# Eight of sixteen recurrence slots moved from the joint stage into the projection stage, with the head variance and the first states placed earlier

## The diff under test

Eight slots of the recurrence are issued by `part_one`: slots 0 to 7 on VectorE stand among the last operations of the projection stage, their spreads stand between the matrix products of TensorE, and their `read_state` at the end of GpSimd's list. The joint stage keeps slots 8 to 15, in turns 1, 2, 4, 5, 7, 8, 10 and 11 (`LATER`), and all four gathers, in turns 0, 1, 8 and 14. The second half of the head outputs, their variance, its reciprocal and the root are computed at the end of the joint stage in place of the beginning of the next projection stage, and the heads are scaled before `finish(f)`. The initial states are centred before the last waits of the projection stage, and their first two copies on ScalarE stand right behind the decays, as do the copies of the values' middle part. Banks of PSUM are given out anew for this.

```diff
...
         KEY, XA, H1, TD1, TD2, VB, KB, RB, GTB, UB = (
-            (2, 3), (0, 1), (0, 1), 2, (3, 0), (1, 2), (3, 0), (1, 2), (3, 0), 1)
+            (2, 3), (0, 1), (0, 1), 2, (3, 0), (1, 2), (2, 3), (2, 3), (4, 5), 6)
         VAL, OTB, VAR, W1B, SPR, WOB, XB, FKB, FRB, FVB, HTB, QB = (
-            6, (4, 5), 7, (4, 5), 6, (4, 5), (6, 7), (4, 5), (6, 7), (4, 5), (6, 7), (4, 5))
+            6, (4, 5), 7, (4, 5), 7, (4, 5), (6, 7), (4, 5), (6, 7), (4, 5), (6, 7), (2, 3))
...
+
+        AHEAD = 2 * Q
+        LATER = {1: 8, 2: 9, 4: 10, 5: 11, 7: 12, 8: 13, 10: 14, 11: 15}
+        GATHERED = {0: 0, 1: 1, 8: 2, 14: 3}
...
                     finish(f)
                 if c is not None:
                     residual(c)
+                if a is not None:
+                    for n in range(AHEAD):
+                        read_state(a, n)
 
             def part_two(r, a):
 
                 for t in range(NST):
-                    if r is not None:
-                        read_state(r, t)
+                    if r is not None and t in LATER:
+                        read_state(r, LATER[t])
                     if a is not None:
                         less_max(a, t)
...
                     act.wait_ge(a_ew, a * 2 + h + 1)
                     eng.activation(wS[:, h, :, 1:L], ew[:, h, :, 0:L - 1], ACT.Exp, scale=-1.0).then_inc(a_w, 1)
 
+            def head_root(c):
+                act.wait_ge(d_vi, c + 1)
+                act.wait_ge(p_sp, c)
+                eng.activation(rg[:, :], vi[:, :], ACT.Sqrt).then_inc(a_sd, 1)
+
             def part_one(a, c, f):
 
-                if c is not None:
-                    half_out(c, 1)
...
-                if c is not None:
-                    act.wait_ge(d_vi, c + 1)
-                    act.wait_ge(p_sp, c)
-                    eng.activation(rg[:, :], vi[:, :], ACT.Sqrt).then_inc(a_sd, 1)
...
                     else:
                         value_parts(a)
                         decays(a)
+                    for h in range(2):
+                        act.wait_ge(d_lo, a * 2 + h + 1)
+                        eng.activation(part[1][:, h * T:(h + 1) * T], rest[:, h, :], ACT.Copy).then_inc(a_mid, 1)
+                    for k in range(2):
+                        first_states(a, k)
...
-                    for h in range(2):
-                        act.wait_ge(d_lo, a * 2 + h + 1)
-                        eng.activation(part[1][:, h * T:(h + 1) * T], rest[:, h, :], ACT.Copy).then_inc(a_mid, 1)
-                if f is not None:
-                    norm(2, f, x3, x3)
-                if a is not None:
                     act.wait_ge(d_a, a * NST)
                     act.wait_ge(d_z, a * 2)
                     copies(a, p_k, a_k, KB, kT)
+                if f is not None:
+                    norm(2, f, x3, x3)
...
-                    if r is not None and t == 9:
+                    if r is not None and t == 0:
+                        first_states(r, 2)
+                    if r is not None and t == 3:
                         half_out(r, 0)
-                    if r is not None and t in (6, 10):
-                        first_states(r, t // Q + 1)
+                        first_states(r, 3)
                     if a is not None:
                         exps(a, t)
...
+                if r is not None:
+                    half_out(r, 1)
                 if a is not None:
                     for t in range(NST - 2, NST):
                         probs(a, t)
+                if r is not None:
+                    head_root(r)
 
...
 
...
+            def head_variance(c):
+                dve.wait_ge(p_var, c + 1)
+                eng.tensor_scalar(vs[:, :], bank[VAR][:, 0:P], 1e-5, None, ADD).then_inc(d_vs, 1)
+                dve.wait_ge(d_vs, c + 1)
+                dve.wait_ge(a_sd, c)
+                eng.reciprocal(vi[:, :], vs[:, :]).then_inc(d_vi, 1)
+
+            def scaled_heads(c):
...
             def part_one(a, c, f):
...
+                if c is not None:
+                    scaled_heads(c)
                 if f is not None:
                     finish(f)
                 if a is not None:
...
+                    center_states(a)
                     next_moments(a + 1)
...
+                if c is not None:
+                    mixed(0)
+                if a is not None:
+                    dve.wait_ge(a_k, a * 2 + 2)
+                    recur(a, 0)
+                if c is not None:
+                    mixed(1)
+                if a is not None:
+                    recur(a, 1)
+                    recur(a, 2)
+                    bonus(0)
+                    recur(a, 3)
+                    bonus(1)
+                    recur(a, 4)
+                    gate(0)
+                    recur(a, 5)
+                    gate(1)
+                    recur(a, 6)
                     for h in range(2):
                         dve.wait_ge(p_us, a + 1)
                         dve.wait_ge(a_v, a * 2 + h + 1)
                         dve.wait_ge(q_lo, a * 2 + h + 1)
                         eng.tensor_tensor(uv[:, h, :], b(UB), vT[:, h, :, :].rearrange("p b l -> p (b l)"), MUL).then_inc(d_uv, 1)
-                    center_states(a)
+                    recur(a, 7)
 
             def part_two(r, a):
 
                 for t in range(NST):
                     if a is not None and t >= 4:
                         averages(a, t - 4)
-                    if r is not None:
-                        recur(r, t)
+                    if r is not None and t in LATER:
+                        recur(r, LATER[t])
                     if a is not None:
                         maxima(a, t)
                     if r is None and t == NST - 1:
...
-                    for t in range(NST - 4, NST):
+                    for t in range(NST - 4, NST - 1):
                         averages(a, t)
+                if r is not None:
+                    head_variance(r)
+                if a is not None:
+                    averages(a, NST - 1)
...
             def spread(g, t):
 
                 if t == 0:
-                    pe.wait_ge(d_g2, g * 2 + 2)
-                elif t == 1:
-                    pe.wait_ge(d_uv, g * 2 + 2)
-                else:
+                    pe.wait_ge(a_ew, g * 2 + 2)
+                    pe.wait_ge(a_v, g * 2 + 2)
+                elif t >= 2:
                     pe.wait_ge(d_a, g * NST + t - 1)
                 if t == 0:
...
+                        pe.wait_ge(d_t1, g * 2)
                     else:
                         pe.wait_ge(a_sq, g * 2 + 1)
                     mm(b(RO), C(C_PV), uv[:, jh, :], start=True, stop=False, skip_group_check=True)
...
             def scores(g, t, r):
                 bb, h = divmod(t, 2)
                 if t == 0:
-                    if r is not None:
-                        pe.wait_ge(d_uv, r * 2 + 2)
-                        pe.wait_ge(d_g2, r * 2 + 2)
...
                 m.then_inc(p_s, 1)
 
-            def turn_probs(g, t):
+            def turn_probs(g, t, r):
                 pe.wait_ge(a_ex, g * NST + t + 1)
+                if t == 0 and r is not None:
+                    pe.wait_ge(d_g2, r * 2 + 2)
...
-            def values(g, t):
+            def values(g, t, r):
                 bb, h = divmod(t, 2)
                 pe.wait_ge(a_pt, g * NST + t + 1)
                 if t == 0:
                     pe.wait_ge(d_V, g * 4 + 4)
+                    if r is not None:
+                        pe.wait_ge(d_uv, r * 2 + 2)
...
+
+            def head_variance(c):
+                pe.wait_ge(a_sq, c * 2 + 2)
+                for h in range(2):
+                    for t in range(NT):
+                        i = mm(bank[VAR][H * t:H * t + H, 0:P], Ct[:, C_AVG:C_AVG + H], sq[:, h, t * P:(t + 1) * P],
+                               start=(h == 0), stop=(h == 1))
+                i.then_inc(p_var, 1)
+
+            def spread_roots(c):
+                pe.wait_ge(a_sd, c + 1)
+                for t in range(NT):
+                    i = mm(bank[SPR][:, t * P:(t + 1) * P], C(C_SPR + t), rg[:, :], start=True, stop=True)
+                i.then_inc(p_sp, 1)
 
...
+                    spread_roots(c)
...
-                            i = mm(bank[VAR][H * t:H * t + H, 0:P], Ct[:, C_AVG:C_AVG + H], sq[:, h, t * P:(t + 1) * P],
-                                   start=(h == 0), stop=(h == 1))
-                    i.then_inc(p_var, 1)
                 if a is not None:
...
-                if c is not None:
-                    pe.wait_ge(a_sd, c + 1)
-                    pe.wait_ge(d_V, c * 4 + 4)
-                    for t in range(NT):
-                        i = mm(bank[SPR][:, t * P:(t + 1) * P], C(C_SPR + t), rg[:, :], start=True, stop=True)
-                    i.then_inc(p_sp, 1)
...
-                    pe.wait_ge(d_vs, c + 1)
+                    pe.wait_ge(d_V, c * 4 + 4)
                     turn(c, as_tokens(oc), XB, p_xT[1], a_xn[1])
...
```

(98 more changed lines are left out.)

12 lines of the change are left out of this document (removed).

## The computation

```python
def _block(x, state, ...):                      # recurrent block
    xa = _ln(x, ln1_w, ln1_b)
    sx = concat([state[:, 1:2] - xa[:, :1], xa[:, :-1] - xa[:, 1:]], 1)
    xxx = tanh((xa + sx * maa_x) @ maa_w1).reshape(b, l, 5, DM)
    xxx = einsum('blfd,fde->blfe', xxx, maa_w2)
    xk, xw, xv, xr, xg = xa + sx * (maa_stack + xxx)      # five mixes
    w = exp(-exp(time_decay + tanh(xw @ td_w1) @ td_w2))
    r, k, v = xr @ Wr.T, xk @ Wk.T, xv @ Wv.T
    g = silu(xg @ Wg.T)
    def step(s, rkvw):                          # over the 64 tokens, state 8x8 a head
        a = k_t[..., :, None] * v_t[..., None, :]
        out = einsum('bhi,bhij->bhj', r_t, u * a + s)
        return a + w_t[..., :, None] * s, out
    _, out = scan(step, s0, ...)
    og = (out - mean) / sqrt(var + 1e-05)       # per head
    x1 = x + ((og * gn_w + gn_b) * g) @ Wo.T
    xc = _ln(x1, ln2_w, ln2_b)                  # then the channel mix
    sx2 = shifted difference of xc
    rr = sigmoid((xc + sx2 * ffn_maa_r) @ Wfr.T)
    kk = square(relu((xc + sx2 * ffn_maa_k) @ Wfk.T))
    return x1 + rr * (kk @ Wfv.T)

def _gqa_forward(h, enc, mask, ...):            # cross attention, 32 heads, 8 KV heads
    q, k, v = h @ Wq + bq, enc @ Wk + bk, enc @ Wv + bv
    attn = softmax(q k' / sqrt(HD) + mask)
    x = (attn v) @ Wo + bo + h
    return layernorm(x) * gamma + beta
```

## Where the time went without the edit

| what | before |
|---|---|
| time, median of 3 | 620.12 us |
| the profiled execution, its time / span | 620.68 us / 618.9 us |
| PE, DVE, ACT, POOL busy in the span | 487.2, 411.7, 230.6, 244.4 us |
| L696 DVE scan of a slot, x64 | 1413 ns each, 90.5 us |
| L691 DVE product of a slot, x64 | 668 ns each |
| L345 POOL states times r, x64 | 1271 ns each |
| L725 and L730 DVE mask add and maximum, x64 each | 673 and 686 ns each |
| L351 POOL subtraction of the maximum, x64 | 1041 ns each |
| PE busy in tenths, 40 slices | 1797457799679889899688889799687886578973 |
| DVE busy in tenths, 40 slices | 3446995973389966883499948853799917426741 |

### One profiled run, no edit

The page is one execution under the profiler, slowest core; times in us unless marked ns, Lnnn a source line. Parts: engine busy times, 40 slices in busy tenths (PEclk is TensorE's granted clock), DMA queues, the critical chain, the costliest instruction groups (busy, mean ns, idle before and its releaser), DMA issues.

```text
span 618.9 us, 7090 instructions
## 1 busy us (share of the span) xinstructions
PE 487.2 (79%) x2168; PEld 301.9 (49%) x2168; DVE 411.7 (67%) x764; ACT 230.6 (37%) x405; POOL 244.4 (39%) x256
## 2 busy tenths in 40 slices
PE   1797457799679889899688889799687886578973
PEld 0232004436356566436356655455366664257972
DVE  3446995973389966883499948853799917426741
ACT  3033022345433446065423345172433432365531
POOL 1032552132256640248166630546366610254442
PEclk9979557799988998799899999799789987699986
DMA  9302000101000010002100011012000000000000
GB/s 325 129 1 51 1 5 30 38 1 51 0 1 1 1 57 1 34 19 68 34 2 1 1 56 34 0 41 78 0 0 0 0 17 34 1 34 1 1 2 34
DMA packets 9356, 18.30 MB, mean 30 GB/s; under 512 B 1328, under 2 KB 5744, under 8 KB 9328
## 3 DMA queue, kind: packets, MB, share of 16 engines
q1 hardware_dynamic: 8240, 14.56, 7.2%
q10 hardware_dynamic: 1088, 3.41, 1.5%
HBM read 12.72 MB, written 2.10 MB: 24 GB/s over the span
## 4 chain that ended last, share of the span: by engine, by line
PE 38%; issue 26%; DVE 15%; POOL 15%; ACT 3%; DMA 1%; POOLq 1%; SPq 0%; DVEq 0%; ACTq 0%
PE bank L926 15%; PE bank L936 11%; POOL xm L351 9%; POOL SA L345 4%; DVE SA L696 4%; PE bank L1128 3%; PE bank L1013 2%; PE bank L947 2%; DVE SA L691 2%; PE bank L919 1%; DMA rowt<-rows 1%; PE bank L1121 1%; DVE tj L676 1%; DVE xm L725 1%; ACT qd L585 1%
## 5 line engine op out<-in xcount | busy, mean ns | idle before, releaser
L345 POOL TENSOR_TENSOR SA<-SA,rT 128x512 f32<-128x512 f32 x64 | 81.3, 1271 | 111.8 <-DVE SA L696 111.8
L696 DVE TENSOR_TENSOR_SCAN SA<-wS,SA 128x512 f32<-128x512 f32 x64 | 90.5, 1413 | 2.5
L992 PE MATMUL bank<-kd,qd 128*128 128x256 f32 x256 | 75.3, 421 | 17.7 <-ACT qd L585 12.7
L1013 PE MATMUL bank<-Vd,xm 128*128 128x18 f32 x512 | 67.2, 265 | 27.2 <-DVE On L739 26.8
L464 ACT ACTIVATE xm<-xm 128x512 f32<-128x512 f32 x64 | 40.3, 630 | 124.3 <-POOL xm L351 124.3
L1013 PEld LDWEIGHTS bank<-Vd,xm 128*128 128x128 f32 x512 | 63.9, 195 | 45.6 <-issue 40.9
L351 POOL TENSOR_TENSOR xm<-xm,nmx 128x512 f32<-128x512 f32 x64 | 66.6, 1041 | 36.6 <-DVE nmx L730 35.2
L926 PE MATMUL bank<-xm,Wt 128*128 128x512 f32 (+1 forms) x144 | 67.6, 610 | 2.5 <-DVE tj L676 2.5
L329 POOL TENSOR_TENSOR xm<-tj,xs 128x512 f32<-128x512 f32 x24 | 27.7, 1176 | 104.6 <-DVE tj L676 82.7
L992 PEld LDWEIGHTS bank<-kd,qd 128*128 128x128 f32 x256 | 51.5, 209 | 30.6 <-ACT qd L585 18.1
L725 DVE TENSOR_TENSOR xm<-bank,mt 128x512 f32<-128x512 f32 x64 | 43.0, 673 | 25.8 <-PE bank L992 25.8
(11 more groups left out here) (126 smaller groups left out, 764.1 us busy)
## 6 DMA issues: line engine op xcount, KB each, us to landing
xt<-x SPq DMA_DIRECT2D x5, 512.0 KB, 3.4
ct<-ctxT SPq DMA_DIRECT2D x4, 512.0 KB, 3.2
hid<-x SPq DMA_DIRECT2D x4, 512.0 KB, 3.4
Wt<-wpack ACTq DMA_DIRECT2D x1, 1856.0 KB, 12.3
out<-x SPq DMA_DIRECT2D x3, 512.0 KB, 2.6
Wt<-wpack ACTq DMA_DIRECT2D x1, 1024.0 KB, 7.7
mt<-mask SPq DMA_DIRECT2D x8, 128.0 KB, 2.7
xn<-sx SPq DMA_DIRECT2D x8, 128.0 KB, 3.0
```

The source lines that it names most:

```text
L345: eng.tensor_tensor(at, at, rT[:, (t // Q) % 2, :, :], MUL).then_inc(q_pr, 1)
L696: eng.tensor_tensor_scan(at.rearrange(fl), wS[:, h, :, :].rearrange(fl), at.rearrange(fl), 0.0, MUL, ADD).then_inc(d_sc, 1)
L992: m = mm(bank[SCB[t % 2]][:, 256 * i:256 * i + 256], qd[:, h, bb, 2 * i:2 * i + 2, :].rearrange("p g l -> p (g l)"), kd[:, h, bb, :, :].re ...
L1013: m = mm(bank[OB][:, 18 * i:18 * i + 18], PTs[:, t % 2, 2 * i:2 * i + 2, :].rearrange("p k s -> p (k s)"), Vd[:, bb, 2 * h + i % 2, :, :]. ...
```

## Measured

Change in run time: -3.1%.

The changed kernel takes 601.54 us (median of 4 runs, 599.35 to 604.6) against 620.49 us for the kernel before on the same chips; the ratio is 0.9688, with a 95% interval of 0.9658 to 0.9717. The profiled execution took 599.35 us, its span is 597.5 us.

The account below looks back on a forecast made before the run. VectorE was taken to bound the joint stage. Per pair of stages -8.5 + 6 - 3 + 2 = -3.5 us, three times -10.5; first stage 2.5, last projection stage 4; sum -17 us: 603 us, 8 in 10 between 590 and 614.

Parts of the forecast that it names:

- main mechanism: Joint stage: VectorE, busy 52.87 of 57 us, bounds it; eight of 16 turns lose their recurrence, slots fill VectorE's projection-stage gap.
- joint stages, three: Joint stage: eight turns fall from 3.53 to 2.3 us, 9.8 us less, counted as 8.5 us per stage.
- later start of the attention, three: End of projection stage: old work of 7.5 us and eight slots of 16 to 19 us delay attention about 6 us.
- wait for the scaled heads, three projection stages: Projection stage: the early variance takes away TensorE's wait of 2.92 us, about 3 us per stage.
- end of the joint stage: TensorE waits about 2 us for ScalarE's second half before its last probabilities are turned.
- last stages: The last projection stage gives 4 us.
- first stage: Gives 2.5 us: its slots wait for parts of the values, so most of the recurrence alone stays.
- The reduction: Joint stage: 9.8 us counted as 8.5 us, since TensorE, busy 46.68 us, comes close to being the limit.
- slow scans, of 1.82 us: Projection stage: a VectorE scan meeting GpSimd's product takes 1.82 us against 1.22 us.
- The danger named: Projection stage: slots slowed by GpSimd and TensorE's in-order waits delay attention 12 us, joint stage gives 6: 628 us; slower 0.08.

## Looking back

### Why the prediction was right

The forecast was 603 us, 590 to 614 us; 601.54 us was measured. The main mechanism holds and is shown by runs, but several terms were mis-sized and their errors cancelled in part.

In what follows a slot is one product and one scan of the recurrence on VectorE; a joint stage runs one group's recurrence beside another's attention, and its length is taken from the first to the last addition of the attention's mask. This is the forecast's sum beside the profiled executions, in us (the difference of the two spans is 21.4 us, that of the medians 19 us):

| term | forecast | measured |
|---|---|---|
| joint stages, three | -25.5 | -31.6 |
| later start of the attention, three | +18 | +13.4 |
| wait for the scaled heads, three projection stages | -9 | -8.6 |
| end of the joint stage | +6 (three) | +9.0 (two; the third is in the last stages) |
| last stages | -4 | -3.9 |
| first stage | -2.5 | +0.3 |

The main cause of the gain is that the joint stage was bound by VectorE and eight of its sixteen products and scans now run where VectorE was mostly idle. A joint stage takes 42.7 us instead of 52.8 to 53.5 us, three times over, 31.6 us in all. With only a dummy product and scan put into each of the eight freed turns it took 53.3, 53.3 and 52.8 us again, although TensorE's spreads and GpSimd's products stayed outside and the gathers stayed early. With the eight slots moved and the heads' variance and root left where they were, the kernel took 598.69 us (ratio 0.9641), as fast as the full change within the intervals. The prediction gave this term 8.5 us a stage: 9.8 us from freed turns of 2.3 us instead of 3.53 us, held down because TensorE might become the limit; 10.1 to 10.7 us were measured. The seven freed turns between the two mask adds took 2.1 us each in the mean, and TensorE was busy 38.29 of 42.80 us, so its limit was near and not reached. The reduction was not needed.

The delay of the attention was forecast at 6 us and was 4.1 to 4.7 us. The forecast's picture of the stretch was good: VectorE's list, some 7.5 us of old work and eight slots of 16 to 19 us, was to run without a gap from the first channel-mix product to about 312 us, and this stretch took 26.4 us with VectorE busy for 25.85 us. What was off is the present start: the first mask add stood at 307.6 us in the kernel before, so that 312 us was 4.4 us later and not 6. What the forecast did not see is what the delay is made of. With GpSimd's products and residual add in that stretch cut to one column, the stretch took 21.9 us with all eight slots in it, against 21.7 us without any before: undisturbed, the slots fit into VectorE's idle time for nothing, and nearly the whole delay is contention with GpSimd. One scan took 3.03 us beside GpSimd's 2.35 us residual add and the product behind it, where 1.23 us is the undisturbed time; two more scans took 1.58 us each, and the two bonus products (of r, u and k) 1.68 and 1.69 us where 0.72 and 0.73 us is. The forecast had foreseen slow scans, of 1.82 us, and neither the one of 3.03 us nor the bonus products.

The removal of TensorE's wait for the scaled heads, ahead of the product with Wo, was forecast at 3 us per projection stage; 0.5, 5.0 and 3.1 us came, a mean of 2.9 us. These differences hold effects of the moved slots too. Set against the kernel that has the slots moved and the heads not, the heads' move took 1.8, 2.4 and 3.8 us off, a mean of 2.7 us.

The term that was furthest off for its size is the wait at the end of the joint stage, forecast at 2 us and measured at 4.5 us. TensorE waits 3.02 us for ScalarE's squares with the variance ahead of the next input's transposes, and ScalarE makes the root ahead of the next stage's inputs; the prediction counted the first of the two alone, and not in full. It also had no term for TensorE's clock, which was granted at 0.89 in these ends and at 1.00 before; the same instructions with the same wait of 3.02 us took 13.7 us at 1.00 at one end of the kernel with GpSimd's early work cut short, and 15.2 us at 0.89 in the full change, so of the 4.5 us about 3.0 us are the order of work and 1.5 us the clock. With the variance, the second half and the root placed behind what the next stage waits for (and VectorE's last averages ahead of the variance), this stretch was 11.0 us instead of 15.6 us, and the kernel took 594.0 us (ratio 0.9583, interval 0.9566 to 0.9600).

This longer end is why moving the heads on top of the slots brought nothing that can be measured. Against the kernel with the slots alone it costs 5.3 us at each of two ends, 10.6 us, and the three shorter projection stages give back 8.0 us. The heads' move by itself, without any slot, had brought about 10 us (612.08 us, ratio 0.9839), but with the variance and the second half in a later place than in the full change; of the 13 us by which the full change misses the sum of the two parts, the late placement brought back 6.5 to 7.5 us, and the rest is not explained by a run.

The first stage was forecast to give 2.5 us and lost 0.3 us. Its recurrence did end 2.0 us earlier (98.0 to 96.0 us), and 2.3 us went back at the end, where variance and root stand between the last scan and the next shift (6.1 us before, 8.4 us after). The last stages were forecast at 4 us and gave 3.6 + 0.3 = 3.9 us.

The danger named, that the slots delay the attention by 12 us, did not come: VectorE was busy 25.85 of the 26.40 us of that stretch, so TensorE's in-order waits hardly held it up.

### What to carry to other kernels

When one engine bounds a stage and is half idle in the stage ahead, work can be moved there cheaply; here it cost only what it collided with. So look at which other engine will read the same memory at that time, and not at the sum of durations alone. Two moves that each gain can together gain no more than the better one when the second puts a waiting instruction into an in-order list ahead of work that does not need it; try such a reduction behind what the next stage starts with, and check who waits for it there (here that gained about 7 us, although the first group's stage became 3.6 us longer). To prove what bounds a stage, put dummy work of the same size back on one engine alone, and read the dummies' own durations before the stage's.

### What the runs showed of the hardware

The length of a VectorE instruction beside GpSimd hung on where its inputs lie. Dummy products of the same [128 x 504] size, put into the freed turns of the joint stage, took 672 ns in the median with one input in PSUM and one in SBUF, also where GpSimd worked during the whole of them, and 1370 ns with both in SBUF. Two of the latter had no GpSimd instruction beside them and took 674 ns. A scan with both inputs in SBUF took 1.23 us when GpSimd was still, in most cases 1.58 or 1.82 us beside its work, and 3.29 us at most. The Trainium skill, page "SBUF — State Buffer", section "Who interferes with whom", says that a VectorE instruction with two SBUF inputs contends with a GpSimd instruction that reads SBUF, and that one with at most one SBUF input, outside the modes that use two ports, does not; both traces with dummies agree (1370 against 672 ns). GpSimd paid too: beside the slots moved ahead its first four products took 1.72 to 2.19 us, and 1.27 us later in the same stretch.

TensorE's pause at the end of the joint stage often went with a lower granted clock in that window, but its length did not fix the clock. Without this pause the clock was 1.00 in both such windows of the kernel before, and also with the slots alone, with the heads alone and with the variance placed late. With a pause of 3.02 us it was 0.89 twice in the kernel after, and 1.00 and 0.80 in the kernel with GpSimd's early work cut short. What made the difference between these is not shown. With dummies that read PSUM in the freed turns, and a pause of 4.78 us, it was 0.72 in the middle stage, and the four matmul records of the first key projection spanned 3.46 us there instead of 1.96 us: part of the stretch ran at the lower level of 1.2 GHz, the rest at 2.4 GHz. So part of what such a wait costs can be paid behind it. The windows of that kernel, the joint stage and its end (start:end, length, busy of PE, PEld, DVE, ACT, POOL with counts, granted clock, DMA share, GB/s):

```profile
324.00:377.30 53.30, 42.28 (x253) 32.45 (x251) 51.45 (x85) 19.16 (x36) 25.82 (x23) 0.93 0.03 12
377.30:398.00 20.70, 15.90 (x88) 12.52 (x89) 4.37 (x14) 6.02 (x10) 1.04 (x1) 0.72 0.04 14
```

A change of ScalarE's function set showed as a load of 1.28 us ahead of the root and again ahead of the next tanh; there are nine loads before and nine after, only their place moved.
